# Rounds of three steps, and values on their own round, in iterations 8 to 13 of a softmax attention

### What does this kernel compute?

```python
q = (x @ Wq.T + bq); k = (x @ Wk.T + bk); v = (x @ Wv.T + bv)      # x is layer-normed, D = 1024
q = _apply_rope(q, cos, sin); k = _apply_rope(k, cos, sin)
scores = softmax(einsum('bhqd,bhkd->bhqk', q, k) / sqrt(D))
out = einsum('bhqk,bhkd->bhqd', scores, v)
x = x + out @ Wo.T
# then: feed-forward with one of 8 experts, linear attention, feed-forward
```

### What does the change do?

In iterations 8 to 13 a query block has three rounds, of 3, 3 and 2 steps, in place of four of 2. A round first issues all scores of the next round, then the values of its own steps (not of the round before), then its filler. Round numbers w stay, with w % 4 == 3 left out. The plan of these iterations is laid anew over the 24 rounds left: most units run whole; one of k, v, q in four places and the output unit at w = 29 are in halves, in rounds w % 4 == 1 and 2; tr stands at 2 and 18. DVE normalises a block at its own w % 4 == 2. The router's ACT step moves by two steps.

```diff
+    TRIPLE = range(8, 14)
+    def slots():
+        out = []
+        for w in range(NIT * 32):
+            it, G, k = w // 32, w % 32 // 4, w % 4
+            if it not in TRIPLE:
+                out.append((w, 2 * w, 2 * w + 2))
+            elif k < 3:
+                lo = it * NTL + G * 8 + 3 * k
+                out.append((w, lo, lo + (3, 3, 2)[k]))
+        return out
+    SLOTS = slots()
+    def norms_at(w):
+        it, G = w // 32, w % 32 // 4
+        if it in TRIPLE:
+            return ([(it - 1, 7)] if w == TRIPLE[0] * 32 else []) + ([(it, G)] if w % 4 == 2 else [])
+        return [((w // 4 - 1) // 8, (w // 4 - 1) % 8)] if w > 0 and w % 4 == 0 and (w // 4 - 1) // 8 not in TRIPLE else []
...
-            put_unit(1, ("tr", it - 1, 1), 8)
-        put_unit(17, ("tr", it, 0), 8)
+            put_unit(2 if it in TRIPLE else 1, ("tr", it - 1, 1), 8)
+        put_unit(18 if it in TRIPLE else 17, ("tr", it, 0), 8)
...
         elif it < 14:
-            project((2, 9, 18, 25), (4, 4), (4, 4), (4, 4))
+            for g_, ws in enumerate(((1, 4, 5), (8, 9, 12), (16, 17, 20), (21, 24, 28))):
+                for a, w in zip("kvq", ws):
+                    put_unit(w, (a, j, g_), *((4, 4) if w in (5, 9, 21) else (8,)))
...
-        for w in (0, 8, 15, 16, 24, 31):
+        for w in (0, 13, 14, 16, 25, 26, 29):
             if (it, w) in SPARE:
-                put_unit(w, SPARE[it, w], 8)
+                put_unit(w, SPARE[it, w], *((4, 4) if w == 29 and SPARE[it, w][0] == "o" else (8,)))
...
-        nt = NIT * NTL
-        for w in range(nt // 2 + 1):
-            if 2 * w + 3 < nt:
-                pe_scores(t, 2 * w + 2)
-                pe_scores(t, 2 * w + 3)
-            if w > 0:
-                pe_values(t, 2 * w - 2)
-                pe_values(t, 2 * w - 1)
-            if w < nt // 2:
-                unit, lo, hi = fillers(w)
-                if unit:
-                    pe_unit(t, unit, lo, hi)
+        done = 0
+        for (w, first_step, end_step), (_, next_first, next_end) in zip(SLOTS, SLOTS[1:] + [(None, 0, 0)]):
+            for i in range(next_first, next_end):
+                pe_scores(t, i)
+            ready = end_step if w // 32 in TRIPLE else first_step
+            for i in range(done, ready):
+                pe_values(t, i)
+            done = max(done, ready)
+            unit, lo, hi = fillers(w)
+            if unit:
+                pe_unit(t, unit, lo, hi)
+        for i in range(done, NIT * NTL):
+            pe_values(t, i)
...
-            if w > 0 and w % 4 == 0:
-                dve_norm(v, (w // 4 - 1) // 8, (w // 4 - 1) % 8)
+            for it, G in norms_at(w):
+                dve_norm(v, it, G)
```

More of the change, by code:

```diff
@@ L382, in plan @@
                 put_unit(18 + u, ("o", 1, u), 8)
-        for w in (0, 8, 15, 16, 24, 31):
+        for w in (0, 13, 14, 16, 25, 26, 29):
             if (it, w) in SPARE:
-                put_unit(w, SPARE[it, w], 8)
+                put_unit(w, SPARE[it, w], *((4, 4) if w == 29 and SPARE[it, w][0] == "o" else (8,)))
         return at
-    ROUTER_AT = {(9, 24): 0, (9, 31): 1, (10, 15): 2, (10, 24): 3}
-    spare = [(8, w) for w in (8, 15, 16, 24, 31)]
-    spare += [(it, w) for it in range(9, 14) for w in (0, 8, 15, 16, 24, 31) if (it, w) != (10, 16)]
+    ROUTER_AT = {(9, 26): 0, (9, 29): 1, (10, 13): 2, (10, 25): 3}
+    spare = [(8, w) for w in (13, 14, 25, 26, 29)]
+    spare += [(it, w) for it in range(9, 14) for w in (0, 13, 14, 25, 26, 29) if (it, w) != (10, 14)]
     spare += [(14, 0), (14, 16)]
@@ L1688, in act_attn_a @@
                          ).then_inc(sm["ex"], N("ex", i))
-            if i == 10 * NTL + 33:
+            if i == 10 * NTL + 31:
                 act_router(a, 1, 0, 7)
```

### What did one profiled run look like?

One profiled execution on the slowest core, in us unless ns is written; L12 is line 12 of the kernel. 1 busy time (PEld: TensorE's weight loads), 2 busy tenths in 40 slices (PEclk: granted clock), 3 DMA queues, 4 the chain that ended last, 5 costly groups with the idle time before them and its releaser, 6 DMA issues.

```text
span 2869.9 us, 69218 instructions; the slowest of 8 cores (2850.1 to 2869.9 us)
## 1 busy us (share of the span) xinstructions
PE 2790.5 (97%) x25922; PEld 1520.5 (53%) x25922; DVE 1014.1 (35%) x1874; ACT 1630.3 (57%) x1900; POOL 1028.9 (36%) x1127
## 2 busy tenths in 40 slices
PE   5999999999999999999999999999999999999999
PEld 3666666666666665444444444555555544444444
DVE  5222225422222223322222214666666522222222
ACT  6999999988888896122232223455554522222222
POOL 6544446544444343032252213233324322232221
PEclk9999999999999999999999999999999999999999
DMA  6231123222122248533455115222215361443110
GB/s 153 45 60 31 45 67 89 55 62 65 48 76 77 57 113 184 160 83 89 104 109 112 59 52 132 72 77 74 67 60 127 73 147 56 113 91 96 59 59 37
DMA packets 106239, 239.21 MB, mean 83 GB/s; under 512 B 21888, under 2 KB 42432, under 8 KB 105920
## 3 DMA queue, kind: packets, MB, share of 16 engines
q1 hardware_dynamic: 77392, 173.65, 18.6%
q0 software_dynamic: 28528, 61.14, 14.0%
HBM read 211.92 MB, written 67.11 MB: 97 GB/s over the span
## 4 chain that ended last, share of the span: by engine, by line
PE 92%; DMA 2%; ACT 2%; DVE 2%; issue 2%; POOL 0%; SPq 0%; DVEq 0%; ACTq 0%; POOLq 0%
PE wide L1098 15%; PE wide L1120 15%; PE bank L1010 10%; PE wide L990 9%; PE wide L1151 8%; PE wide L1172 8%; PE bank L956 7%; PE bank L1274 4%; PE bank L967 4%; PE bank L960 4%; PE bank L1172 4%; DMA f_xt<-xs 2%; PE wide L1203 1%; PE wide L882 1%; PE bank L882 1%
## 5 line engine op out<-in xcount | busy, mean ns | idle before, releaser
L1687 ACT ACTIVATE e_sb<-wide 128x1024 bf16<-128x1024 f32 x1024 | 975.3, 1041 | 98.0 <-PE wide L990 76.5
L1120 PE MATMUL wide<-h_sb,w2s 128*128 128x512 bf16 x2048 | 456.7, 381 | 6.0 <-ACT rs_sb L1722 6.0
L1695 ACT ACTIVATE h_sb<-wide,b1f 128x512 bf16<-128x512 f32 x256 | 176.3, 689 | 479.7 <-PE wide L1098 479.5
L1098 PE MATMUL wide<-f_xnT,w1s 128*128 128x512 bf16 x2048 | 447.7, 379 | 0.1
L1010 PE MATMUL bank<-v_h,e_sb 128*128 128x65 bf16 x8192 | 348.3, 194 | 9.7 <-DVE on L1337 5.4
L1010 PEld LDWEIGHTS bank<-v_h,e_sb 128*128 128x128 bf16 x8192 | 285.9, 98 | 119.2 <-issue 118.6
L990 PE MATMUL wide<-q_h,k_h 64*128 64x256 bf16 x4096 | 323.2, 273 | 14.8 <-ACT e_sb L1687 11.4
L1098 PEld LDWEIGHTS wide<-f_xnT,w1s 128*128 128x128 bf16 x2048 | 200.0, 98 | 240.9 <-issue 0.6
L1120 PEld LDWEIGHTS wide<-h_sb,w2s 128*128 128x128 bf16 x2048 | 199.7, 99 | 239.1 <-issue 11.6
L529 POOL TENSOR_TENSOR rt<-rsw,sin_t 128x512 bf16<-128x512 bf16 x128 | 147.6, 1153 | 355.1 <-DMA rsw<-raw 355.1
L1722 ACT ACTIVATE rs_sb<-wide,b2f 128x512 bf16<-128x512 f32 x128 | 87.9, 689 | 323.9 <-PE wide L1120 320.8
(11 more groups left out here) (258 smaller groups left out, 3353.6 us busy)
## 6 DMA issues: line engine op xcount, KB each, us to landing
f_xt<-xs SPq DMA_DIRECT2D x64, 512.0 KB, 4.6
x_res<-xin SPq DMA_DIRECT2D x44, 512.0 KB, 4.9
rsw<-raw SPq DMA_DIRECT2D x512, 32.0 KB, 1.9
xs<-x_res SPq DMA_DIRECT2D x32, 512.0 KB, 3.2
xs<-f_xt SPq DMA_DIRECT2D x32, 512.0 KB, 5.1
b_xt<-xs SPq DMA_DIRECT2D x32, 512.0 KB, 3.3
xs<-b_xt SPq DMA_DIRECT2D x32, 512.0 KB, 2.6
yout<-f_xt SPq DMA_DIRECT2D x32, 512.0 KB, 4.7
```

Source lines behind the costliest of these rows:

```text
L1098: ins = t.matmul(half[fc % 2], f.w1[s][:, c, fc * 128:(fc + 1) * 128], f.xnT[G % 2][:, c, :], start=(c == 0), stop=(c == NCH - 1))
L1120: ins = t.matmul(half[2 + jc % 2], f.w2[s][fc // 8][:, fc % 8, jc * 128:(jc + 1) * 128], f.h[:, fc, :], start=(fc == 0), stop=(fc == NFC - 1))
L1687: a.activation(e_sb[i % NE][:], wide[i % 3][:].rearrange("p a b -> p (a b)"), AF.Exp, scale=INV_SCALE_A).then_inc(sm["ex"], N("ex", i))
L1695: a.activation(F_[n].h[:, fc, :], half[fc % 2], AF.Gelu, bias=b1f[:, s, fc:fc + 1]).then_inc(sm["hev"], N("hev", (n, G, fc)))
```

### How long did it take before?

| | |
|---|---|
| time, median of 3 runs | 2875.82 us (2875.21 to 3153.11) |
| the profiled execution: time, span | 2872.0 us, 2869.9 us |
| spans of the 8 cores | 2850.1 to 2869.9 us |
| PE busy | 2790.5 us, 97% |
| ACT busy | 1630.3 us, 57% |
| all 1024 exponentials, L1687 | 975.3 us busy, 1041 ns each |
| share of PE in the chain of waits | 92% |

### Did it help?

The kernel now needs 0.75% more time.

| | before | after |
|---|---|---|
| time, median | 2875.55 us | 2898.61 us |
| median of the fast runs | 2875.27 us | 2897.76 us |
| ratio, after to before | | 1.0075, 95% interval 1.0061 to 1.0089 |
| profiled execution: time, span | 2872.0, 2869.9 us | 2897.76, 2895.5 us |
| PE's share of the chain of waits | 92% | 89% |

One of the four runs of each kernel was slow (3153.11 and 3326.61 us), so differences between kernels, and the times of the experiments, are taken from medians of fast runs. The change costs 23 us, 0.8%. An iteration is taken from the start of its first exponential to the start of the next iteration's. One by one, 8 to 13: 68.0, 71.3, 71.3, 70.2, 70.9, 70.5 us before; 75.2, 73.1, 78.2, 73.7, 73.5, 73.4 us after.

The account below looks back on a forecast made before the run. PE was taken to bound iterations 8 to 13. Waits for ACT of 24 us, less 10.6 us of PE work removed, made it 13 us slower: 2889 us, range 2864 to 2905.

Parts of the forecast that it names:

- What bounds the kernel: Iterations 8 to 13: PE is the bound, waiting 2.7 us in 400 on exponentials; the six iterations take about 422 us.
- What is removed: One round of four goes in 48 blocks of iterations 8 to 13: 48 x 0.22 = 10.6 us less on PE.
- The sum's own term: On PE, each change between half-row scores and full-row rest costs about 0.11 us, twice a round.
- What is added: After third rounds with short fillers PE waits for ACT, 0.6 us in four blocks, 1.0 in two: 27 us over six iterations.
- The discount: Bits the sum leaves out were to fill some of PE's 27 us of waits for ACT, so 24 was taken.
- The other side: If whole units leave ACT enough queued steps at third rounds, the waits vanish and the 10.6 us gain stays: 2865 us.
- Normalisation and filler bank: Neither adds time: normalisation hides behind over a microsecond of filler and scores; single-bank fillers are apart by more than DVE's evacuation.

### Why was the prediction right in direction and short by 10 us?

The prediction said 2889 us, 13 slower; the time is 2898.61, 23 slower and inside its range of 2864 to 2905.

- **The main cause, shown.** PE waits for ACT at the first round of a query block, because the third round of the block before, which issues three steps of scores to an ACT that has run dry, holds only a half unit or a transpose, and PSUM lets scores run three steps ahead. With half of each exponential of these iterations left out, so that ACT holds up nothing but at the router, the changed kernel takes 2859.63 us in place of 2897.76: ACT's pace costs 38 us. With the fillers alone moved, so that nearly every third round has a whole unit, it takes 2876.65 us: 21 us of the 38 hang on where the short fillers stand. Of the remaining 17 us, some 13 are late scores that the trace of that kernel still shows, after its second rounds, at the entry to iteration 8 and around the router; the rest stays open.
- **What bounds the kernel, right.** PE was said to be the bound before, waiting for exponentials only 2.7 us in 400. With half of each exponential of these iterations left out the kernel before takes 2874.51 us, ratio 0.9998.
- **What is removed, mis-sized.** One round less in each of 48 blocks was put at 48 x 0.22 = 10.6 us. With ACT out of the way in both, the two kernels differ by 14.9 us, and by 2.6, 3.2 and 3.2 us in iterations 11 to 13, where the sum has 1.8. The sum's own term came out: the changes are worth 1.7 us an iteration in these traces. What it left out is a wait in the kernel before: with one bank for all fillers, the first matmul of a new unit waits until DVE has emptied the bank, and a round of two steps (0.54 us of scores, 0.52 of values) is back too early. In the trace before, such a unit starts 0.15 or 0.25 us after DVE's end each time, and these delays come to 1.1, 1.5 and 1.5 us in iterations 11 to 13. In the changed kernel with half the exponentials they are 0.2 us or less, as a round with three steps of scores or of values takes 1.27 us or more ahead of its filler.
- **What is added, the step that failed in size.** The waits were put at 0.6 us in four blocks and 1.0 us in two, 4.4 us an iteration, and then 24 us in all. They are 0.88 and 1.30 us, 6.1 us an iteration, and 6.8 to 8.7 us in iterations 8 to 10, where the entry and the router's short pieces come on top. The sum let ACT's three steps take 3.26 us from the round's first score; they take 3.55, since ACT starts 0.55 us after that score and not 0.2, and PE resumes about 0.12 us after the last exponential. The pace of ACT erred the other way: the sum has 1.014 us a step, read from seven exponentials of the kernel before that did not run back to back (their starts are 0.92 and 1.09 to 1.12 us apart in turn), but where ACT has its input six in a row take 5.61 us. An exponential of 1.02 us starts 0.92 us after the one before, or a little less. The Trainium skill, ScalarE: Activation LUTs, section What ACT_TABLE_LOAD costs, says that back-to-back activations overlap by about 93 ns; by that rule six take an estimated 5.65 us, and the trace agrees (5.61).
- **The discount, wrong.** The prediction took 27 us of waits down to 24 for what the sum leaves out. What it left out added time. Iterations 8 and 10 take 75.2 and 78.2 us beside 73.5 in the last three. At the entry to iteration 8 the last values of iteration 7 now stand behind scores that wait for three exponentials, and the next block's values follow at once, so PE waits 1.0 us for the normalisation. Most of this iteration's excess, though, goes with the clock that follows: the five cores whose granted clock falls to 1.2 GHz for 3.4 us there take 75.1 to 75.3 us, the three where it stays up 73.8 or 73.9. In iteration 10 PE stands still for 3.1 us while ACT loads two tables for the router's Gelu, and the clock is at 1.2 GHz for 10.2 us; with those loads taken out the iteration takes 75.2 us and the stretch is 6.8 us long. The kernel before has such a stop too, of 2.7 us, and 6.8 us at 1.2 GHz, so only a part of this is the change's.
- **The other side, not met.** Faster at 2865 us was to come if ACT was not dry at those rounds. It was dry: ACT had idled 1.19 and 0.33 us before the first exponential of the two blocks read in iteration 10. With ACT made fast the gain is there.
- **Normalisation and filler bank, right** for the kernel after in the steady iterations, and missed for the kernel before, where the filler bank did hold PE up, as said above. PE waits 0.3 us for DVE's normalisation from 620 to 1020 us. At the entry to iteration 8 it is about 1 us, once:

```profile
576.79 0.39 PE L1015 MATMUL wide<-q_h,k_h 64*128 64x256 bf16 x4 [0.41 <-ACT e_sb L1713]
577.11 0.68 PE L1035 MATMUL bank<-v_h,e_sb 128*128 128x65 bf16 x16
577.64 2.85 ACT L1713 ACTIVATE e_sb<-wide 128x1024 bf16<-128x1024 f32 x3 [0.99 <-PE bank L1035]
577.90 0.18 DVE L1360 RECIPROCAL rsum<-bank 128x4 f32<-128x4 f32 x1 [3.77 <-PE bank L1035]
578.18 0.42 DVE L1363 TENSOR_TENSOR on<-bank,rsum 128x256 bf16<-128x256 f32 x1
578.75 1.40 PE L1035 MATMUL bank<-v_h,e_sb 128*128 128x65 bf16 x24 [0.96 <-DVE on L1363]
```

The granted clock behind it, third figure from the end, on core 0 and then on core 2, where it stays up:

```profile
578.00:582.00 4.00, 3.25 (x50) 2.64 (x51) 0.50 (x2) 3.64 (x5) 2.11 (x2) 0.61 0.02 3
578.00:582.00 4.00, 4.00 (x63) 2.40 (x58) 0.75 (x1) 3.05 (x4) 2.31 (x2) 1.00 0.01 4
```

### What carries over to other kernels?

When two engines trade tiles through a few buffers, check every round and not the average: the engine that issues n steps is back after its own work of that round, and the other needs n steps and a start-up. PE had the longer total here (67.4 us an iteration with ACT out of the way, against 64 exponentials at 0.92 us, 59 us) and still lost 6.1 us to waits, because its rounds were uneven and the short one stood where the most steps had just been handed over. Put the long filler into the round that issues the most steps to a dry partner. And price such a loop with the partner's work halved: the two kernels with half the exponentials separated a gain of 15 us from a loss of 38 that the plain comparison shows as one number. And look for waits on a shared buffer by the start times of the first matmul behind each hand-over: of 1.1 to 1.9 us an iteration at the filler bank the list of waits showed 0.8 us in all of 620 to 1020 us.

### What did the runs show of the hardware?

- ACT started 0.55 us after the start of the first score of a round of three (730.97 to 731.52, 739.75 to 740.30 us). The profile gives the four matmuls of such a step 0.39 us.
- A wait of PE in the profile can be shorter than what it costs: rows of 0.52 us stood for 0.88 us of lost issue time, as iterations of 73.5 and 67.4 us confirm. In the kernel before, most delays at the bank of the fillers, 0.1 to 0.2 us each, had no row at all; the unit started 0.15 or 0.25 us after DVE's end.
- The granted clock was 0.50, that is 1.2 GHz, from 759.8 to 770.0 us in the kernel after; seven recorded matmuls of 512 columns took 3.19 us there and 1.67 us at full clock. It fell 0.2 us after PE's last matmul before a stop of 3.1 us, so almost all of that stop came after the fall; ahead of it PE had run a unit of 16 single-column matmuls (756.33 us, 1.92 us long), scores and values. In the run without table loads it fell at 759.2 us, behind the same unit, though PE had waited 0.4 us at most; on one core of that run it did not fall. The Trainium skill, TensorE: Matmul & The Clock Gate, Part 1, section What's actually happening, has the clock follow how busy PE has recently been. That it stays low through the stop fits this; what made it fall ahead of the stop no run here takes apart.
- The router's switch of tables cost ACT 1.28 us each way: the Gelu started 1.30 us after the first load, the next exponential 1.29 us after the second. The Trainium skill, ScalarE: Activation LUTs, section What ACT_TABLE_LOAD costs, gives the load 1283 ns, which this trace has, and about 2.66 us for a switch with its drain, which this trace does not have. With both loads taken out iteration 10 got 3.0 us shorter, where two such switches would be 5.3 us, an estimate from that page's figure.
